# Rotated queries and keys: one transpose of a sum in place of two accumulated transposes

### What is the reference?

```python
def rotary_xpos(q, k):
    ...
    q = q * cos * scale + rotate_half(q) * sin * scale
    k = k * cos / scale + rotate_half(k) * sin / scale
    return (q, k)

def _layer(x, wqkv, qs, ksc, wo, lg, lb, w1, b1, w2, b2):
    h = shift_token(x)
    q, k, v = jnp.split(h @ wqkv, 3, axis=-1)      # 8 heads of 64
    q = l2norm(q) * qs
    k = l2norm(k) * ksc
    q, k = rotary_xpos(q, k)
    o = local_attention(q, k, v)                   # window 128, looks one window back
    x = x + o.transpose(0, 2, 1, 3).reshape(b, n, INNER) @ wo
    ...                                            # feed-forward block
```

### Which lines change?

After its three products each engine adds the sine part to the cosine part in place, behind a wait on its own products, and only then signals that they are ready. TensorE transposes part 0 alone. The semaphores `q_turned` and `k_turned` are new; `rotate` on VectorE serves the queries and the halo tile's keys.

```diff
@@ POOL: rotate_keys
-                ins.then_inc(k_prod, 1)
+                ins.then_inc(k_turned, 1)
+                pool.wait_ge(k_turned, n + 1)
+                pool.tensor_tensor(rot[:, 1, 0, :], rot[:, 1, 0, :], rot[:, 1, 1, :], ALU.add).then_inc(k_prod, 1)
@@ TensorE: transpose_rotated
                 for hp in range(HP):
-                    for a in range(2):
-                        mm = pe.matmul(bank[:, hp * P:(hp + 1) * P], rot[:, i, a, hp * P:(hp + 1) * P],
-                                       ident[:, :], start=(a == 0), stop=(a == 1), is_transpose=True)
+                    mm = pe.transpose(bank[:, hp * P:(hp + 1) * P], rot[:, i, 0, hp * P:(hp + 1) * P], ident[:, :])
                 mm.then_inc(done, 1)
@@ VectorE: rotate, rotate_queries, rotate_halo_keys
-            def rotate(l, t, i, src, done):
+            def rotate(l, t, i, src, n, turned, done):
...
-                ins.then_inc(done, 1)
+                ins.then_inc(turned, 1)
+                dve.wait_ge(turned, n + 1)
+                dve.tensor_tensor(rot[:, i, 0, :], rot[:, i, 0, :], rot[:, i, 1, :], ALU.add).then_inc(done, 1)
...
-                rotate(l, t, 0, ps[4][:, :], q_prod)
+                rotate(l, t, 0, ps[4][:, :], n, q_turned, q_prod)
...
-                rotate(0, 0, 1, khat[:, :], k_prod)
+                rotate(0, 0, 1, khat[:, :], 0, k_turned, k_prod)
```

More of the change, by code:

```diff
@@ L264, in program @@
         q_squared, q_summed, q_clipped, q_inverted = sems("q_squared q_summed q_clipped q_inverted")
-        q_prod, khat_ready, k_prod, qT_ps, kT_ps, q_hi, q_lo, k_hi, k_lo = sems(
-            "q_prod khat_ready k_prod qT_ps kT_ps q_hi q_lo k_hi k_lo")
+        q_turned, q_prod, khat_ready, k_turned, k_prod, qT_ps, kT_ps, q_hi, q_lo, k_hi, k_lo = sems(
+            "q_turned q_prod khat_ready k_turned k_prod qT_ps kT_ps q_hi q_lo k_hi k_lo")
         scored, maxed, bias_ready, exped, pT_ps, pTA_ready, pTB_ready, pv_done = sems(
```

### Where does the old version spend its time?

The page is one execution under the profiler, slowest core; times in us unless marked ns, Lnnn a source line. Parts: engine busy times, 40 slices in busy tenths (PEclk is TensorE's granted clock), DMA queues, the critical chain, the costliest instruction groups (busy, mean ns, idle before and its releaser), DMA issues.

```text
span 338.4 us, 5386 instructions; the slowest of 8 cores (326.0 to 338.4 us)
## 1 busy us (share of the span) xinstructions
PE 302.3 (89%) x1944; PEld 260.7 (77%) x1944; DVE 206.2 (61%) x534; ACT 151.0 (45%) x349; POOL 163.5 (48%) x156
## 2 busy tenths in 40 slices
PE   0893795969999999999998999999999989997996
PEld 0662763756979798798997999788888878896995
DVE  2258877854546382868277745355848497667561
ACT  1468232434736282736433251282828283922120
POOL 2227802590766749252045248349494946023550
PEclk9996798776888888888886888889999999999899
DMA  6898300000000000023001000160000000000101
GB/s 159 213 344 285 99 1 0 1 3 0 1 2 8 2 0 10 1 54 143 10 11 59 2 0 0 55 195 2 1 10 0 10 0 11 0 10 8 33 1 47
DMA packets 9777, 15.11 MB, mean 45 GB/s; under 512 B 1470, under 2 KB 8267, under 8 KB 9752
## 3 DMA queue, kind: packets, MB, share of 16 engines
q1 hardware_dynamic: 9464, 14.62, 14.1%
q0 software_dynamic: 288, 0.16, 0.4%
HBM read 13.63 MB, written 0.66 MB: 42 GB/s over the span
## 4 chain that ended last, share of the span: by engine, by line
PE 65%; DVE 16%; ACT 7%; issue 4%; DMA 3%; POOL 3%; SPq 1%; POOLq 0%; ACTq 0%; DVEq 0%
PE ps L959 12%; PE ps L1025 11%; PE ps L891 10%; PE ps L908 6%; PE ps L974 5%; PE ps L1035 5%; PE ps L937 4%; ACT probs L683 4%; PE ps L947 3%; DMA xq<-x_seq 3%; PE ps L927 2%; DVE rowmax L1340 2%; PE ps L853 1%; PE ps L966 1%; PE ps L814 1%
## 5 line engine op out<-in xcount | busy, mean ns | idle before, releaser
L466 POOL TENSOR_TENSOR rn<-ssum,minus_half 128x8 f32<-128x8 f32 x21 | 35.0, 1668 | 42.4 <-DVE ssum L1285 42.2
L683 ACT ACTIVATE probs<-ps,negmax,rn 128x256 f32<-128x256 f32 x80 | 44.1, 567 | 22.8 <-DVE negmax L1344 22.5
L891 PE MATMUL ps<-attn_hi_sb,xT 128*128 128x512 f32 x128 | 49.6, 446 | 0.0
L535 POOL TENSOR_TENSOR hidl<-hid,hidh 114x256 fp32r<-114x256 f32 (+3 forms) x24 | 21.1, 878 | 54.3 <-DVE hidh L1432 54.3
L1340 DVE TENSOR_REDUCE rowmax<-ps 128x2 f32<-128x512 f32 x40 | 27.4, 684 | 27.4 <-PE ps L937 27.4
L959 PE MATMUL ps<-values,pT 128*128 128x64 f32 x320 | 41.7, 290 | 0.5 <-ACT pT L692 0.5
L959 PEld LDWEIGHTS ps<-values,pT 128*128 128x128 f32 x320 | 41.1, 209 | 1.0 <-ACT pT L692 1.0
L891 PEld LDWEIGHTS ps<-attn_hi_sb,xT 128*128 128x128 f32 x128 | 27.7, 217 | 6.5
L1025 PE MATMUL ps<-hnTh,w_hi 128*114 128x256 f32 (+3 forms) x96 | 31.9, 332 | 0.5 <-DVE hnTl L1419 0.5
L1025 PE MATMUL ps<-hnTh,w_lo 128*114 128x256 f32 (+3 forms) x96 | 30.9, 322 | 0.0
L1025 PE MATMUL ps<-hnTl,w_hi 128*114 128x256 f32 (+3 forms) x96 | 30.9, 321 | 0.0
(11 more groups left out here) (160 smaller groups left out, 706.6 us busy)
## 6 DMA issues: line engine op xcount, KB each, us to landing
attn_w<-wqkv SPq DMA_DIRECT2D x2, 1536.0 KB, 15.2
w_flat<-w SPq DMA_DIRECT2D x2, 1364.0 KB
w_in<-w SPq DMA_DIRECT2D x2, 570.0 KB
xq<-x_seq SPq DMA_DIRECT2D x2, 512.0 KB, 7.7
attn_w<-wo SPq DMA_DIRECT2D x2, 512.0 KB, 10.4
rows<-rows SPq DMA_DIRECT2D x1, 769.0 KB
xw<-xw SPq DMA_DIRECT2D x1, 768.0 KB, 9.5
state<-x_own SPq DMA_DIRECT2D x1, 768.0 KB, 17.4
```

Of the source, the lines that this page charges most:

```text
L466: pool.tensor_tensor(rn[:, t % 2, c], ssum[:, c], minus_half[:, 0:H], ALU.pow).then_inc(inverted, 1)
L535: pool.tensor_tensor(hidl[0:MW[m], m, 0:width], hid[0:MW[m], m, 0:width], f32(hidh[0:MW[m], m, 0:width]), ALU.subtract).then_inc(hid_lo, 1)
L683: act.activation(probs[:, a, i, :], ps[2 * a + i // 2][:, (i % 2) * D:(i % 2 + 1) * D], ACT.Exp, scale=rn[:, t % 2, H + h:H + h + 1], bias ...
L891: mm = pe.matmul(bank[:, :], xT[:, a, c, at:at + P], wqkv_s[b][:, c, i * INNER:(i + 1) * INNER], start=(c == n == 0), stop=(c == DC - 1 an ...
```

### What were the times without the change?

| | before |
|---|---|
| median of 3 runs | 342.48 us (341.52 to 342.55) |
| profiled execution, its own time | 340.17 us |
| profiled execution, span of the slowest core | 338.4 us |
| granted TensorE clock, that core | 0.872 |
| PE busy | 302.3 us (89%) |
| DVE busy | 206.2 us (61%) |
| POOL busy | 163.5 us (48%) |
| ACT busy | 151.0 us (45%) |

### What happened to the run time?

Slower: a run takes 5.1% more time than it did.

The change made the kernel slower: 361.41 us, the median of four runs (358.04 to 362.27), where the kernel before took 342.39 us in the same comparison. The ratio is 1.051, with a 95% interval from 1.033 to 1.068. In some runs, of either kernel, the cores of one die show a lower granted clock and take longer, and ratios here leave these runs out, so that a ratio and two medians need not agree to the last digit.

The account below looks back on a forecast made before the run. It took TensorE to be the bound in the middle of an attention step; 4.2 + 1.3 - 0.3 - 0.3 = 4.9 us saved turned 342.48 into about 337.6 us, with 335.0 to 341.0 at 8 chances in 10.

Parts of the forecast that it names:

- The price of the two sums: One 128x512 sum each: about 0.69 us on VectorE, about 1.23 us on POOL, scaled from 1.64 us for 682 columns.
- POOL's products end at 127.22, so the keys are summed at about 128.55: First layer, step at 124 us: POOL's sum of the keys fits before their transposes, due at about 129.0.
- the margin of 0.45 us: First layer, step at 124 us: keys summed at about 128.55, transposes due at about 129.0, fitting by some 0.45 us only.
- priced one step: Second layer's last step: with POOL's sum four transposes end at 282.7 where the sixteen ended at 282.43, 0.3 us lost.
- half a gain on the three others: Second layer's three other steps: half of the gain taken, 1.3 us, with eight transposes worth 0.88 us.
- The queries, which the forecast had ready ahead of their transposes: First layer, step at 124 us: queries summed by 126.5 and squared by 127.2, transposes starting at 128.47 anyway.
- the worth of the transposes: Eight of sixteen transposes saved: about 1.05 us a first-layer step, 4.2 us for four; 0.88 us in the second layer.
- The other side: POOL's sum dearer, keys late every step; second-layer steps and start lose some 0.5 us each: about 345 us; slower, 0.08.

### Why the prediction failed

- **The main cause.** The prediction said 337.6 us, and the change takes 361.4. TensorE now waits for POOL's sum of the keys, 12.8 us over the ten tiles by the page after, and in more than half of the second and third steps it then runs at 1.2 GHz for 6.8 us. The same step with the same wait of 1.2 us took 20.4 us where the clock fell and 18.1 us where it did not, and 17.1 us before the change. The experiments agree. In cores that were never granted 0.81, leaving out those in which the cross-attention ahead of the change was slow, the kernel before takes 326 to 329 us and the change 351 to 354. With twelve useless transposes in the wait they take 339 to 341 us, and with the keys' transposes moved behind the next block of TensorE work, which covers the wait, 332 to 340 us, with every sum in place.
- **The price of the two sums** was right: 0.69 us on VectorE as forecast, and 1.26 us on POOL where 1.23 was forecast.
- **The step that failed** is "POOL's products end at 127.22, so the keys are summed at about 128.55", against transposes due at 129.0. It treats the two engines as if neither touched the other. VectorE's sum runs at the same time as POOL's two half products and stretches them from 1.41 to 1.94 us, which alone uses up the margin of 0.45 us. In the very step that was read, in a core granted 0.81 as there, POOL now takes 4.61 us from the normalised keys to the end of its sum, where the forecast had 4.07, and TensorE waits 0.71 us. With the keys' sum kept and the queries' left out, in the second layer at full clock, the wait was 0.56 us and the clock stayed up: 347.0 us.
- **The margin was read at a slow clock.** It came from a core granted 0.81, where TensorE itself was late: from the normalised keys (124.48) to the first transposes (128.47) there were 4.0 us. At full clock the step after has 2.8 us from 115.36 to 118.16, and POOL's way from there is 4.6 us, to 119.96. The second layer runs at full clock in every core from its second step on; there the prediction priced one step and put half a gain on the three others without reading them. Those four steps cost 8.1 us, where 1.0 was to be gained. The queries, which the forecast had ready ahead of their transposes, are so in the step that was read and not everywhere: in the first step of each layer TensorE waits 0.75 us for them at full clock.
- **The clock was no term of the sum.** A wait was priced at its own length. In a core after, the granted clock read 0.50 for the 6.8 us that follow the wait, and the fall costs 2.4 us a step (20.42 against 18.06 us with the same wait), where the wait itself is 1.2 us.
- **A second loss shows where the wait is taken away.** POOL's list comes later by the stretched products, and by its sum where it has one, and what it does next, splitting weights, meets the softmax. `negmax` on VectorE, 0.16 us alone, took 1.65 us when it began beside POOL's 1.66 us split, and 3.00 us beside the larger one. With the queries' sum alone this made the step 17.8 us at full clock where it was 17.1, though four transposes were saved, and the kernel took 344.6 us, 1.1% more than before. It is no part of the change's own loss: there `negmax` is held up for 2.2 us in all in the slowest core, and before for 2.1. The Trainium skill has the mechanism: its page "SBUF — State Buffer", under "Who interferes with whom", says that a VectorE instruction with two SBUF inputs contends with a GpSimd instruction that reads SBUF, and that this contention is an exclusive lock. The traces agree: `negmax` ended within 0.02 us of the split. The page also counts `tensor_scalar` among those that can contend, under conditions on its operands, and a 128x8 one took 1.19 us beside POOL's sum and 0.17 without it.
- **What was right** is the worth of the transposes, where nothing waits. At the granted clock 0.81 four of them gave 0.53 us (18.44 against 18.97 us a step). With the sums for tiles 2 to 4 only, their wait covered and POOL's larger split moved, four steps of a layer took 64.8 us, against 66.7 with the same orders and no sums, and the kernel 340.1 us against 343.1 (the runs of the two overlap by 0.4 us). So neither the load of the sums as such nor a lower number of matmuls is the cause.
- **The other side** that the prediction named, the keys late in every step, is what happened, though not for the reason that it gave, a dearer sum on POOL. It was put at 345 us because it had a loss of some 0.5 us a step, where the wait alone is 1.2 us at full clock, and no clock behind it.

Not settled: how the loss divides between the wait, the clock and VectorE's longer operations in each core, since cores differ in which steps fall to the low clock; and why the same wait brings the clock down in one step or core and not in another.

### What carries over to other kernels?

Work taken from the engine that is the bound and given to idle ones is a gain only if its result is there when that engine wants it: read the margin at the fastest clock that the engine gets in any core, and with the helpers running beside each other. A short wait of TensorE can cost more in the clock behind it than in itself (2.4 us against 1.2 us here), so cover it with the next independent block. And a later POOL list is not free though POOL is idle half the time: look at what VectorE does at the moment to which POOL's next large operations move.

### What did the runs show of the hardware?

- TensorE's granted clock fell to 0.50 (1.2 GHz) for 6.8 us at the end of a wait of 1.2 us within a step, in 16 of the 28 second and third steps at full clock, and in ten it did not. It did not fall in the second and third steps of the second layer with the keys' sum alone, where the wait was 0.56 us; with a wait of 0.75 us, in the second layer of the kernel with sums for tiles 2 to 4 only, it fell in three cores of eight. Sixteen matmuls took 3.52 us in place of 1.90. The page "TensorE: Matmul & The Clock Gate" of the Trainium skill, Part 1, says that the gate passes the full clock for activity and half of it without; the trace agrees in the two levels.
- A third level is in the records: 0.81 in the first layer of most cores before. Cores granted 0.81 lost nothing to the change in the second and third step of that layer (18.3 and 18.9 us, 19.0 before), where most cores at full clock took 20.4 us, and 17.1 to 17.5 before. With TensorE slower, POOL has more time: the waits there are 0.14 and 0.71 us, and not 1.2.
- 120 transposes that nobody reads made the changed kernel some 4 us faster (355.4 us against 358.0 and 360.6), and a core that was never granted 0.81 more than 10 us faster.
